# A decoder layer on one core: the attention loop over pairs of batches, rolled and written out

### What does this kernel compute?

```python
def _L0_attn_ref(x, Wq, bq, Wk, bk, Wv, bv, Wo, bo):
    q, k, v = ...                      # projections, 16 heads of 16
    scores = jnp.einsum('bhqd,bhkd->bhqk', q, k) * scale
    allowed = (j <= i) & (i - j < WINDOW)          # WINDOW = 64
    attn = jax.nn.softmax(jnp.where(allowed, scores, NEG_INF), axis=-1)
    return (attn @ v -> B, S, D) @ Wo + bo

x = x + _L0_attn_ref(_layernorm(x), ...)
x = x + _L0_xattn_ref(ctx, ctx, _layernorm(x), mask, ...)   # softmax over 120 keys
x = x + _L0_ffn_ref(_layernorm(x), w_gate, w_up, w_down)    # act_qdq: scale by max |x| of the whole tensor
```

### Which lines change?

`pipeline`, which every engine calls with its own `body`, walks over all 38 iterations with constants; the loop with the register is gone. The instructions of an iteration and their order are the same.

```diff
@@ -78,7 +78,6 @@
 FIRST_IT, LAST_IT = -LOAD, BATCH - 1 - LAST
-LOOP_FROM, LOOP_TO = 6, BATCH - LOAD
@@ -104,12 +103,7 @@
 def pipeline(eng, body):
 
-    for i in range(FIRST_IT, LOOP_FROM):
-        body(Iteration(i // 2, i % 2))
-    with eng.Fori(LOOP_FROM // 2, LOOP_TO // 2, 1) as pair:
-        body(Iteration(pair, 0))
-        body(Iteration(pair, 1))
-    for i in range(LOOP_TO, LAST_IT + 1):
+    for i in range(FIRST_IT, LAST_IT + 1):
         body(Iteration(i // 2, i % 2))
```

### Where does the old version spend its time?

One profiled execution on the slowest core, in us unless ns is written; L12 is line 12 of the kernel. 1 busy time (PEld: TensorE's weight loads), 2 busy tenths in 40 slices (PEclk: granted clock), 3 DMA queues, 4 the chain that ended last, 5 costly groups with the idle time before them and its releaser, 6 DMA issues. The chain is left out here.

```text
span 1941.4 us, 55360 instructions
## 1 busy us (share of the span) xinstructions
PE 1506.7 (78%) x19716; PEld 1192.8 (61%) x19716; DVE 1611.9 (83%) x2805; ACT 1293.7 (67%) x2198; POOL 919.0 (47%) x891
## 2 busy tenths in 40 slices
PE   0279999888898898898988989984997987100898
PEld 0258888777787787787877878762333432000787
DVE  6668999898898898998988989972887896788786
ACT  0047777676777676776767777763664887687575
POOL 5036878677677776776777768872000000000000
PEclk9789999999899998998999999986999998655899
DMA  2044444334343443433343433322256677684686
GB/s 95 16 115 113 124 111 122 116 105 121 94 126 103 118 120 100 117 107 112 108 126 99 122 103 115 95 78 93 101 208 253 227 256 281 231 289 165 227 310 232
DMA packets 231475, 279.20 MB, mean 144 GB/s; under 512 B 52304, under 2 KB 184672, under 8 KB 231264
## 3 DMA queue, kind: packets, MB, share of 16 engines
q1 hardware_dynamic: 231264, 276.06, 43.9%
HBM read 160.70 MB, written 108.79 MB: 139 GB/s over the span
## 5 line engine op out<-in xcount | busy, mean ns | idle before, releaser
L1014 POOL TENSOR_TENSOR self_p_lo<-self_p,self_p_hi 128x512 f16<-128x512 f32 x256 | 297.2, 1161 | 132.5 <-ACT self_p L740 124.1
L1000 POOL TENSOR_TENSOR cross_u<-cross_y,cross_mx 128x480 f32<-128x480 f32 x256 | 252.9, 988 | 174.8 <-DVE cross_mx L867 173.3
L1014 POOL TENSOR_TENSOR cross_p_lo<-cross_p,cross_p_hi 120x512 f16<-120x512 f32 x256 | 297.1, 1161 | 6.1 <-ACT cross_p L740 6.0
L1614 PE MATMUL bank<-w_down_t,o_hi 128*128 128x256 f16 x384 | 105.7, 275 | 149.5 <-DVE o_lo L1581 149.5
L1067 POOL PARTITION_ALL_REDUCE stats<-stats x5 | 1.8, 357 | 457.6 <-DVE stats L1060 444.7
L738 ACT ACTIVATE self_p_hi<-bank 128x512 f16<-128x512 f32 x256 | 152.4, 595 | 87.3 <-PE bank L608 87.2
L848 DVE TENSOR_REDUCE self_mx<-bank 128x4 f32<-128x512 f32 x256 | 174.6, 682 | 37.0 <-PE bank L574 36.4
L1212 PE MATMUL bank<-x_hl,w_gu_t 128*128 128x512 f16 x384 | 149.0, 388 | 58.9 <-DVE x_hl L1325 27.1
L738 ACT ACTIVATE cross_p_hi<-bank,shift 120x512 f16<-120x512 f32 x256 | 178.7, 698 | 15.2 <-PE bank L608 14.8
L853 DVE SCALAR_TENSOR_TENSOR self_u<-bank,self_mx 128x512 f32<-128x512 f32 x256 | 176.9, 691 | 11.0
L860 DVE SCALAR_TENSOR_TENSOR cross_y<-bank,mask_c 128x480 f32<-128x480 f32 x256 | 165.6, 647 | 21.4 <-PE bank L592 21.4
(11 more groups left out here) (213 smaller groups left out, 5329.2 us busy)
## 6 DMA issues: line engine op xcount, KB each, us to landing
q_stack<-q_scratch SPq DMA_DIRECT2D x192, 128.0 KB, 2.7
raw_up_scratch<-stage SPq DMA_DIRECT2D x32, 768.0 KB, 3.6
f_up_in<-raw_up_scratch SPq DMA_DIRECT2D x32, 768.0 KB, 4.8
d_up_in<-raw_up_scratch SPq DMA_DIRECT2D x26, 768.0 KB, 6.2
q_scratch<-q_t SPq DMA_DIRECT2D x64, 256.0 KB, 2.5
x_scratch<-x SPq DMA_DIRECT2D x64, 256.0 KB, 2.2
k_blk<-k_scratch SPq DMA_DIRECT2D x192, 64.0 KB, 2.4
raw_gate_scratch<-stage SPq DMA_DIRECT2D x16, 768.0 KB, 3.5
```

What stands on the lines that cost most here:

```text
L1000: pool.tensor_tensor(C.u[:, r, :].rearrange("p (h n) -> p h n", h=HU), C.y[:, r, :].rearrange("p (h n) -> p h n", h=HU), C.mx[:, r, :].uns ...
L1014: pool.tensor_tensor(att_.p_lo[0:n, kk % 4, :], att_.p32[0:n, kk % 2, :], att_.p_hi[0:n, kk % 4, :], ALU.subtract).then_inc(att_.s_lo, 1)
```

### How fast was the old version?

| what | value |
|---|---|
| median of 3 runs | 1944.86 us |
| profiled execution, own time | 1943.17 us |
| its span in the trace | 1941.4 us |
| granted TensorE clock, mean share of full speed | 0.919 |
| TensorE matmul busy | 1506.7 us (78%), 19716 instructions |
| VectorE busy | 1611.9 us (83%), 2805 instructions |
| ScalarE busy | 1293.7 us (67%), 2198 instructions |
| GpSimd busy | 919.0 us (47%), 891 instructions |
| instruction queues q8 and q14 | 2.83 MB in 173 packets, 0.31 MB in 38 |

### What was predicted before the run?

VectorE was taken to bound the attention part. 22 iterations falling from 38.1 to about 35.5 us save 57 us, with no busy work added and the feed-forward part untouched: 1944.9 - 57 = 1888 us, range 1872 to 1908 us.

### Did it help?

Run time went down by 3.1%.

Written out, the kernel takes 1883.41 us (median of 4 runs, 1880.64 to 1889.59) against 1946.7 us for the kernel before in the same comparison: a ratio of 0.9686 with a 95% interval of 0.9648 to 0.9724, 63.3 us less. The profiled execution took 1882.14 us and its span is 1880.3 us, 61.1 us less than before.

A forecast was written before the change was run, and what follows sets the result against it.

The forecast's parts named there:

- VectorE sets the pace, and what TensorE loses at the return reaches the end: Attention part: VectorE busy 33.99 of 35.50 us written out; at returns it waits 3 to 4 us each for late scores.
- the two pauses: TensorE standing at the loop's return: 1.69 us ahead of the body's first matmul, 2.28 us a dozen products later.
- The pauses are code that is not there after the backward branch: At the loop's return, TensorE's two issue waits, once per pass of two iterations, were read as code not yet there.
- the second pause: TensorE's 2.28 us stand for issue, a dozen products after the first matmul of the loop body.
- A return costs this much: Attention loop: 38.1 us per iteration against about 35.5 written out; the two named VectorE waits alone about 3.5 us x 11.
- 22 iterations times 2.6 us, 57 us: Attention loop: 22 iterations (11 returns) fall from 38.1 to about 35.5 us each, saving 57 us.
- The other side: written-out code that stalls TensorE in every iteration: Attention part: fetching code stalls TensorE twice 2 us in 24 iterations, 96 us more, 1984 us; slower had chance 0.04.

### Why was the prediction right, and which term was off?

The prediction was 1888 us (1872 to 1908), 57 us less than before; the measurement is 1883.41 us, 63.3 us less. The main cause of the gain is that the code of TensorE's loop over two iterations, some 2,234 instructions by the program's listing, had to be fetched anew at each return, and that TensorE stood still for it in front of VectorE, which sets the pace. With TensorE alone written out and the four other engines looped, the kernel took 1895.4 us against 1949.96 us: 54.6 us of the 63.3 us gain.

Point by point:

- *VectorE sets the pace, and what TensorE loses at the return reaches the end.* It held. VectorE's period was 40.76 us with a return and 35.53 us without; written out, all 23 have a mean of 35.40 us, at 95% VectorE busy. With TensorE alone looped, the two pauses stood (19.0 and 20.0 us in 10 passes) and the kernel took 1940.88 us.
- *The pauses are code that is not there after the backward branch.* The prediction only read it from two waits for "issue" (for nothing that the profile shows) at the same places in each pass; it is now shown. Without any change to the computation, 120 further instructions ahead of the loop removed the second pause and, in spite of 9.5 us that they cost at the start, 25.2 us of the kernel's time; the looped iterations themselves took 35.2 us less. In the trace of the looped kernel the two pauses of a return each end some 2.7 to 2.8 us after a 16 KB code packet has started: one at 511.96 us with the return, matmuls again at 514.63 us, the next at 515.09 us, matmuls again at 517.90 us. That the loop's top lay shortly ahead of a packet's end, so that one return paid twice, is inferred from this and from the shift.
- *A return costs this much.* It depends on the length of the body. With TensorE's body cut to some 1,226 instructions by leaving out work, its loop returned without a pause, and 2 code packets came in 750 us in place of 110 in 765 us. With four iterations in the body of every engine, VectorE's return, which takes 0.3 us with two, took up to 4.2 us. The Trainium skill, "Runtime: NRT & Kernel Launch", section "Instruction fetch mechanics", says that code streams in 16 KiB blocks of 256 instructions, that TensorE's instruction store has 128 KiB or 2048 instructions, and that a taken branch whose target is not in the current window of two pages has to wait for a fetch of the target's page. The two lengths tried here lie on either side of 2048, and the packets have 16 KB. The same section also speaks of a store of only two lines, 32 KiB in lines of 16 KiB; by its 256 instructions to a block the short body would be about five blocks, an estimate from that page, and on TensorE it was not fetched again, so the measurement decides for the larger store here.
- *22 iterations times 2.6 us, 57 us.* This is the term that was mis-sized, a little: the former loop gave back 60.7 us. The sum put 5.2 us on each of 11 returns and nothing on the iterations between; measured were 5.36 us for a return, 59.0 us in all, and 1.6 us in the periods without one. Its level for written-out code, 35.5 us, was read from a written-out stretch of 35.50 us as one iteration of 543 matmuls; that row has 550 matmuls, which makes 35.05 us. With it the sum would have been 22 x 3.05 = 67 us. The undisturbed period written out is indeed 35.12 us. The mean came to 35.40 us mainly because five of the 23 periods took 36.2 to 36.3 us, at a mean granted clock of 0.95, which the prediction did not reckon with. So the nearly right size of this term was in part luck. The runs also show a second, smaller price in the loop: with all engines but TensorE written out, the kernel still gained 9.1 us, and the undisturbed period was 35.12 us where the loop's own second iteration took 35.53 us. In the looped kernel VectorE loses 0.16 us at each of three waits in the layer norms' statistics (10.1 us in 800 us, 0.5 us written out). That these waits' register values are the reason is argued from the trace, and was not tried alone.
- *The other side: written-out code that stalls TensorE in every iteration.* It did not come about. From 400 to 1165 us the written-out kernel fetches 96 packets of TensorE's code where the loop fetched 110, and no matmul waits for issue. Straight code is here fetched ahead of its use. The loop saved TensorE no fetching; it did save the other engines 47 packets of 8 KB.

The price of one return is 54.6 / 11 = 5.0 us, for pauses of 3.4 to 4.5 us together. The clock comes beside them: in a stretch of 5 us behind one return its granted share was 0.57. Over 400 to 1165 us its mean was 0.96 with both pauses, 0.98 with the second one removed and 0.99 written out. How much of the 5.0 us is the clock was not separated.

### What carries over to other kernels?

Count the instructions of each engine's loop body, weight loads included, and look for "issue" waits at its head, once in a pass: on TensorE a body of some 2,234 instructions cost 5.0 us at every return, one of 1,226 showed no pause. Then either write the loop out, at least on the engine concerned (one engine of five gave 54.6 of 63.3 us here), or make the body short enough to stay; a longer body only spreads the price, and can bring it to an engine that was free of it. Where the loop has to stay long, the position of its top in the code is worth something by itself: 35.2 us in the loop here, less 9.5 us for running the 120 instructions that moved it.

### What did the hardware show that was not expected?

- Instructions that do no work made the kernel faster: 120 semaphore increments ahead of TensorE's loop cost 9.5 us at the start, but took one of two pauses out of each return, and the kernel took 25.2 us less. In the looped iterations each removal of that pause gave back 3.2 us, more than its own length of 1.6 to 2.4 us.
- The change between a body that is held and one that is not is complete at the two lengths tried: 110 code packets in 765 us with the long body, 2 in 750 us with the short one.
- A return of VectorE's two-iteration body cost 0.3 us, that of a four-iteration body up to 4.2 us; the loop that was harmless on one engine was not on another.
